# Second norm's columns by transposing transfers, the gate's logits a step later, and the routing work moved to the step boundary

**Trace summary.** The page is one execution under the profiler, slowest core; times in us unless marked ns, Lnnn a source line. Parts: engine busy times, 40 slices in busy tenths (PEclk is TensorE's granted clock), DMA queues, the critical chain, the costliest instruction groups (busy, mean ns, idle before and its releaser), DMA issues.

```text
span 1209.2 us, 31970 instructions
## 1 busy us (share of the span) xinstructions
PE 1158.7 (96%) x9446; PEld 873.7 (72%) x9446; DVE 971.5 (80%) x2516; ACT 805.1 (67%) x1867; POOL 841.6 (70%) x808
## 2 busy tenths in 40 slices
PE   6999999999999999979989999999999999999998
PEld 4777777777777777845545459999989999965555
DVE  5788998888888888888967777777676767779997
ACT  2566666666766666746545557777777777768887
POOL 4436776666677777678878737777777777776664
PEclk9999999999999999989999999999999999999999
DMA  7234444444444442234344325544544444449998
GB/s 215 66 120 122 124 125 135 135 135 130 124 139 141 135 146 71 88 101 109 106 123 124 93 47 108 89 96 94 95 92 96 89 97 96 89 85 195 203 198 171
DMA packets 208055, 143.51 MB, mean 119 GB/s; under 512 B 119036, under 2 KB 186745, under 8 KB 207892
## 3 DMA queue, kind: packets, MB, share of 16 engines
q1 hardware_dynamic: 166868, 93.93, 30.7%
q0 software_dynamic: 36992, 40.97, 15.7%
q10 hardware_dynamic: 4032, 6.57, 2.0%
HBM read 70.38 MB, written 55.96 MB: 104 GB/s over the span
## 4 chain that ended last, share of the span: by engine, by line
POOL 36%; issue 25%; PE 20%; SPq 7%; DVE 5%; ACT 3%; DMA 2%; POOLq 0%; ACTq 0%; DVEq 0%
POOL slots_dram L490 9%; POOL y_dram L1645 6%; POOL slots_dram L1634 6%; SPq L1575 4%; POOL rstd L531 4%; POOL rstd L537 3%; POOL slots_dram L500 3%; POOL emb L460 2%; PE bank L1394 2%; PE bank L1929 2%; PE bank L1396 2%; PE bank L1395 2%; SPq L1576 2%; POOL w_part_lo L480 2%; PE bank L1953 2%
## 5 line engine op out<-in xcount | busy, mean ns | idle before, releaser
L1645 POOL DMA_INDIRECT y_dram<-y_sb,y_row x244 | 269.8, 1106 | 97.5 <-issue 74.5
L1728 ACT ACTIVATE gel_all<-bank,b 128x256 f32<-128x256 f32 x488 | 191.4, 474 | 42.9 <-PE bank L1931 40.6
L1361 ACT ACTIVATE gel_all<-bank,b 128x458 f32<-128x458 f32 x256 | 154.5, 639 | 86.8 <-PE bank L1355 60.1
L1952 PE MATMUL bank<-w_part_hi,hid_all 128*128 x976 | 170.7, 219 | 0.0
L1954 PE MATMUL bank<-w_part_hi,hid_all 128*128 x976 | 169.7, 219 | 0.0
L1953 PE MATMUL bank<-w_part_lo,hid_all 128*128 x976 | 169.7, 219 | 0.0
L1850 DVE CAST hid_all<-gel_all 128x1024 f16<-128x1024 f32 x122 | 85.7, 703 | 98.9 <-ACT gel_all L1728 98.9
L490 POOL DMA_INDIRECT slots_dram<-row_bufs,slot_1st x128 | 131.5, 1027 | 40.7 <-issue 38.2
L1852 DVE TENSOR_TENSOR hid_all<-gel_all,hid_all 128x1024 f16<-128x1024 f32 x122 | 149.5, 1225 | 4.2
L1372 DVE TENSOR_TENSOR hid_all<-gel_all,hid_all 128x916 f16<-128x916 f32 x128 | 142.4, 1112 | 4.4
L1634 POOL DMA_INDIRECT slots_dram<-row_bufs,slot_2nd x96 | 118.2, 1231 | 29.9 <-issue 28.3
(11 more groups left out here) (193 smaller groups left out, 2997.6 us busy)
## 6 DMA issues: line engine op xcount, KB each, us to landing
xin<-in_xmain SPq DMA_DIRECT2D x32, 771.8 KB
x2r_dram<-row_bufs SPq DMA_DIRECT2D x32, 260.0 KB, 2.1
x2t_dram<-x2T SPq DMA_DIRECT2D x32, 229.0 KB, 2.7
x_cols<-x2t_dram ACTq DMA_DIRECT2D x28, 229.0 KB, 3.2
row_bufs<-x2r_dram SPq DMA_DIRECT2D x24, 260.0 KB, 2.9
stage<-in_ffn_w SPq DMA_DIRECT2D x20, 256.0 KB
xin<-in_xrest SPq DMA_DIRECT2D x32, 128.6 KB
y_dram<-y_sb,y_row POOLq DMA_INDIRECT x244
```

Source lines behind the costliest of these rows:

```text
L1361: act.activation(self.gel[:, f // 2 % 2, f % 2, :], self.up_dst(k, f), ACT.Gelu, bias=self.b1[:, f:f + 1]).then_inc(self.gel_ready, 1)
L1645: pool.indirect_dma_start(out=y_dram, in_=y_sb[:, s, c, :], in_offset=None, out_offset=bass.IndirectOffsetOnAxis(ap=y_row[:, s, c:c + 1], ...
L1728: act.activation(gel[:, s8 % 2, f, :], up_bank[s8 % 2][half][:, (f % 2) * TILE:(f % 2 + 1) * TILE], ACT.Gelu, bias=of_expert(b1, SHARED * ...
L1952: pe.matmul(part, h_hi, w2_hi, start=False, stop=False)
```

**Starting point.**

| | us |
|---|---|
| time, median of 3 runs (lowest to highest) | 1209.2 (1205.0 to 1209.6) |
| profiled execution: its time / its span | 1210.96 / 1209.2 |
| TensorE busy | 1158.7 (96%) |
| VectorE busy | 971.5 (80%) |
| GpSimd busy | 841.6 (70%) |
| ScalarE busy | 805.1 (67%) |

**Computes.**

```python
h = concat([tok_ref(x), txt_ref(x_txt)], axis=1)            # (64, 229, 128)
h = h + attn_ref(layernorm(h))      # uv = silu(xn @ uv_w); kernel = relu(q k^T + rel)^2; out = (u * (kernel v)) @ o_w
t = layernorm(h)                                            # the second norm
shared = gelu(t sw1^T + sb1) sw2^T, summed over 2 experts
logits = t @ gate_w.T + gate_b
top_v, top_i = top_k(softmax(logits), 2)
routed = sum over the 2 chosen experts of top_v * (gelu(t rw1^T + rb1) rw2^T + rb2)
out = h + shared + routed
```

**Patch.** The four transposes of the second norm and both copies of their result go. Instead the rows' 16-bit halves, which are written to `row_bufs` anyway, are turned by four transposing transfers from there into `x2T16`, with columns padded so that each transfer writes whole ones; the chunks of an image become 112 and 117 rows. The logits of pair i - 2 are taken in the middle of step i, instead of those of pair i - 1 at its end. `choose` moves to the end of the odd step on VectorE, `rank` behind the first matmuls of the even step on TensorE, `slots` to the front of the even step on VectorE. Behind the loop the pieces of shared-expert work are regrouped so that 3 shared pairs, not 2, are worked on around the last logits. The shared experts' first matmul reads the padded columns as two runs of 229.

```diff
-CHUNKS = ((0, 117), (117, 112))
+CHUNKS = ((0, 112), (112, 117))
+IMG_COLS = CHUNKS[1][0] + P
+PAIR_COLS = 2 * IMG_COLS
+TURN_ROWS = (CHUNKS[0][1], P)
...
 # sync
-            def store_x2(b, parity, buf):
-
+            def turn_x2(b, parity, buf):
+
+                if reaches(b, 2):
+                    sp.wait_ge(lg_done, b - 1)
+                    sp.wait_ge(t_out[parity], 8 * (b - parity))
                 sp.wait_ge(rows_ready, b + 1)
+                for img in range(2):
+                    for c, (at, _) in enumerate(CHUNKS):
+                        n, col = TURN_ROWS[c], img * IMG_COLS + at
+                        sp.dma_start(x2T16[:, parity, :, col:col + n], rows_16[0:n, buf, 2 * img + c, 0:2 * HID],
+                                     transpose=True).then_inc(x2_turned[parity], 16)
                 sp.dma_start(x2r_dram[b], rows_1st[:, buf]).then_inc(r_out[buf], 16)
-                sp.wait_ge(t_ready, b + 1)
+
+            def store_columns(b, parity):
+
+                sp.wait_ge(x2_turned[parity], 64 * (b // 2 + 1))
                 sp.dma_start(x2t_dram[b], x2T16[:, parity].bitcast(FP32).rearrange("p h n -> p (h n)")
                              ).then_inc(t_out[parity], 16)
...
+                if exists(i - 2):
+                    store_columns(i - 2, p)
                 if exists(i - 1):
-                    store_x2(i - 1, 1 - p, (q - 1) % 4)
+                    turn_x2(i - 1, 1 - p, (q - 1) % 4)
...
 # vector, step
+                if p == 0 and exists(i - 4):
+                    slots(j - 2, j % 2, 64 * ((j - 2) // 2))
                 if exists(i + 1):
                     residual(i + 1, 1 - p)
...
                 if exists(i - 1):
-                    x2_low(i - 1, 1 - p)
+                    halves_low(i - 1, (q - 1) % 4)
...
-                if exists(i - 1):
-                    top(i - 1, 1 - p)
-                if exists(i - 1):
-                    halves_low(i - 1, (q - 1) % 4)
-                if p == 0 and exists(i - 2):
-                    choose(j - 1)
+                if exists(i - 2):
+                    top(i - 2, p)
...
-                if p == 1 and exists(i - 3):
-                    slots(j - 1, (q // 2 + 1) % 2, 64 * ((j - 1) // 2) if isinstance(j, int) else 32 * j - (64 if q == 1 else 32))
                 if exists(i):
                     middle(i)
                     mid_variance(i)
...
                 if exists(i):
                     mid_shift(i)
+                if p == 1 and exists(i - 3):
+                    choose(j - 1)
...
 # scalar, step
                     second_norm(i - 1, (q - 1) % 4)
-                    if not drains(i):
-                        columns_hi(i - 1, 1 - p)
+                    halves_hi(i - 1, (q - 1) % 4)
...
 # tensor
             def logits(b, parity):
-                pe.wait_ge(t_ready, b + 1)
-
-                pe.wait_ge(hT_ready, min(b + 5, PAIRS) if isinstance(b, int) else b + 5)
+                pe.wait_ge(x2_turned[parity], 64 * (b // 2 + 1))
+
+                pe.wait_ge(hT_ready, min(b + 6, PAIRS))
...
                 if exists(i + 1):
                     uv(i + 1, 1 - p, 0)
+                if p == 0 and exists(i - 4) and not drains(i):
+                    rank(j - 2)
                 if exists(i):
                     av(i, 0)
...
                 if exists(i):
                     av(i, 1)
-                if exists(i - 1) and not drains(i):
-                    x2_columns(i - 1, (q - 1) % 4)
+                if exists(i - 2) and i != PAIRS - 2:
+                    logits(i - 2, p)
+                if i == PAIRS - 2:
+                    rank(j - 2)
...
                 if exists(i):
                     project(i, 1)
-                if p == 1 and exists(i - 3):
-                    rank(j - 1)
-                if exists(i - 1):
-                    logits(i - 1, 1 - p)
                 if exists(i + 1):
                     uv(i + 1, 1 - p, 3)
                     uv(i + 1, 1 - p, 4)
...
             project(b, 0)
-            x2_columns(b - 1, (b - 1) % ROW_BUFS)
             project(b, 1)
+            logits(b - 2, 1)
+            between(pe, 2)
             rank(GROUPS - 2)
+            between(pe, 3)
             logits(b - 1, 0)
-            between(pe, 2)
-            x2_columns(b, b % ROW_BUFS)
-            between(pe, 3)
+            between(pe, 4)
+            between(pe, 5)
+            between(pe, 6)
             logits(b, 1)
-            between(pe, 4)
+            between(pe, 7)
             rank(GROUPS - 1)
-            between(pe, 5)
+            between(pe, 8)
...
-        pe.matmul(dst, self.w_hi[:, w], self.x_cols[:, parity, 0, :], start=True, stop=False)
...
+        dst = dst.rearrange("p (i n) -> p i n", i=2)
+        hi, lo = (self.x_cols[:, parity, h, :].rearrange("p (i n) -> p i n", i=2)[:, :, 0:SEQ] for h in range(2))
+        pe.matmul(dst, self.w_hi[:, w], hi, start=True, stop=False)
```

More of the change, by code:

```diff
@@ L80 @@
 TINY = 1e-30
-Done = namedtuple("Done", "t_out r_out centred exps tagged again_out scattered ws_done top_kept slots_up mid_ready sil t_ready routed lg_read w_late b2_up")
+Done = namedtuple("Done", "t_out r_out centred exps tagged again_out scattered ws_done top_kept slots_up mid_ready sil routed lg_read w_late b2_up")
 class Own:
@@ L112, in build @@
           w_rel, uv_w, o_w, gamma, beta, g, res, gate_w, gate_b, ffn_w, ffn_b1, shared_b2, routed_b2, out):
-    x2t_dram = nc.dram_tensor("x2t_dram", [PAIRS, P, PAIR_SEQ], FP32).ap()
+    x2t_dram = nc.dram_tensor("x2t_dram", [PAIRS, P, PAIR_COLS], FP32).ap()
     x2r_dram = nc.dram_tensor("x2r_dram", [PAIRS, P, 4, ROW], FP32).ap()
@@ L135, in build @@
         shared_col = sbuf("shared_col", [P, SHARED])
-        x_cols = sbuf("x_cols", [P, 2, 2, PAIR_SEQ], FP16)
+        x_cols = sbuf("x_cols", [P, 2, 2, PAIR_COLS], FP16)
         row_bufs = sbuf("row_bufs", [P, ROW_BUFS, 4, ROW])
@@ L234, in embed_and_attend @@
         stage = sb("stage", [P, 4 * ROW])
-        x2T16 = sb("x2T16", [P, 2, 2, PAIR_SEQ], FP16)
+        x2T16 = sb("x2T16", [P, 2, 2, PAIR_COLS], FP16)
         token_1st = sb("token_1st", [P, NCH])
@@ L243, in embed_and_attend @@
         lgs = sb("lgs", [P, 4, EXPERTS])
-        mx8 = sb("mx8", [P, 4, 8])
+        mx8 = sb("mx8", [P, 2, 4, 8])
         mi8 = sb("mi8", [P, 2, 4, 8], U32)
@@ L286, in embed_and_attend @@
         uv_done, qk_done, av_done, o_done = sem("uv_done"), sem("qk_done"), sem("av_done"), sem("o_done")
-        tr3_done, lg_done = sem("tr3_done"), sem("lg_done")
+        lg_done = sem("lg_done")
+        x2_turned = [sem(f"x2_turned{n}") for n in range(2)]
         hT_ready, xn_ready, t_done, kern_ready = sem("hT_ready"), sem("xn_ready"), sem("t_done"), sem("kern_ready")
@@ L299, in embed_and_attend @@
         hash_set, esum1, esum_ready = sem("hash_set"), sem("esum1"), sem("esum_ready")
-        scaled_ready, residual_ready, t_hi, t_ready = (
-            sem("scaled_ready"), sem("residual_ready"), sem("t_hi"), sem("t_ready"))
+        scaled_ready, residual_ready = sem("scaled_ready"), sem("residual_ready")
         var_ready, rstd_ready, scl_ready, shift_ready = sem("var_ready"), sem("rstd_ready"), sem("scl_ready"), sem("shift_ready")
@@ L419, in sync @@
             step(PAIRS, 0, PAIRS // 2, 0)
+            step(PAIRS + 1, 1, PAIRS // 2, 1)
         def gpsimd(pool):
@@ L524, in keep_top @@
                 settle(pool)
-                pool.tensor_copy(top8[:, bass.ds(4 * b, 4), :], mx8[:, :, :]).then_inc(top_kept, 1)
+                pool.tensor_copy(top8[:, bass.ds(4 * b, 4), :], mx8[:, b % 2]).then_inc(top_kept, 1)
             def front_powers(n, parity):
@@ L544, in step @@
                     return
-                if i < PAIRS and exists(i - 2):
-                    keep_top(i - 2)
+                if exists(i - 3):
+                    keep_top(i - 3)
                 if exists(i - 4):
                     scatter_rows(i - 4, j - 2, q)
-                if i >= PAIRS and exists(i - 2):
-                    keep_top(i - 2)
                 if text_ahead:
@@ L752, in top @@
                 dve.wait_ge(lg_done, b + 1)
-                if not (isinstance(b, int) and b == 0):
-                    dve.wait_ge(top_kept, b)
+                if reaches(b, 2):
+                    dve.wait_ge(top_kept, b - 1)
                 dve.tensor_tensor(lgs[:, :, :], tokb_bank[:, LOGITS_AT:LOGITS_AT + 4 * EXPERTS].rearrange("p (c e) -> p c e", c=4),
@@ L760, in top @@
                 for c in range(4):
-                    dve.max(mx8[:, c, :], lgs[:, c, :]).then_inc(top_ready, 1)
+                    dve.max(mx8[:, parity, c, :], lgs[:, c, :]).then_inc(top_ready, 1)
                 dve.wait_ge(top_ready, 8 * b + 4)
@@ L764, in top @@
                 for c in range(4):
-                    dve.max_index(mi8[:, parity, c, :], mx8[:, c, :], lgs[:, c, :]).then_inc(top_ready, 1)
+                    dve.max_index(mi8[:, parity, c, :], mx8[:, parity, c, :], lgs[:, c, :]).then_inc(top_ready, 1)
```

(131 more changed lines are left out.)

9 lines of the change are left out of this document (removed).

**After the run.** New time over old: 1.0578, so slower.

| | before | after |
|---|---|---|
| time, median of 10 runs, us | 1207.3 (1205.0 to 1213.5) | 1278.1 (1273.3 to 1283.3) |
| ratio, 95% interval | | 1.0578 (1.0552 to 1.0604) |
| span of the profiled execution, us | 1209.2 | 1280.6 |
| TensorE busy, us (share of the span) | 1158.7 (96%) | 1169.9 (91%) |
| VectorE busy, us | 971.5 | 961.0 |

What follows compares the result with a forecast made beforehand. TensorE was taken to bound the loop over pairs, with VectorE a few microseconds behind. Terms of -21, +38, +18 (half believed in) and -4 gave about 31 us slower: 1238 us, range 1200 to 1266.

Steps and rivals of the forecast that it cites:

- The cause: At each even step's begin TensorE's ranking waits for the choice, which follows the middle norm's shift on VectorE; +38 us.
- The length of the wait: TensorE's stall at each of thirteen even-step begins: at least 2.2 us, 29 to 45 us in all, +38 in sum.
- The clock: If the clock falls after the new stalls, each costs 1 to 2 us more, 13 to 26; +18, half believed in.
- The savings: In the loop over pairs, four transposes per step off TensorE save 0.7 us a step, about 21 us.
- Behind the loop: At the loop's end the regrouped pieces may hide the 4.36 us wait for the choice and give 4 us back.
- The strongest other way: In the loop VectorE, rid of some work, reaches the choice before TensorE wants it; about 1186 us; no chance given.

**Why the prediction was wrong in size and right in direction.**

Forecast were 1238 us (1200 to 1266); measured are 1278 us. Slower was right, and so was the cause, but its size was not.

1. **The cause, right.** The ranking at the even step's begin waits for a choice that VectorE makes only after the middle norm of the odd step. In the trace after TensorE stands 59.3 us for it at 13 boundaries, and the lower clock behind them costs 29 us. The kernel before, changed only in where choice, ranking and slots stand, took 1288 us with a wait of 62 us, so this order alone makes a loss of 79 us, more than the net 71 us.

2. **The length of the wait, too small: the step that failed.** For TensorE's wait at the even step's begin the sum took 2.2 us as the least and about 2.9 us as the mean, 38 us at 13 boundaries. Measured are 3.5 to 6.8 us, 4.6 in the mean, 59.3 us in all. The estimate let VectorE begin the norm at or shortly after the projection's end and run it at its old 3.9 us. At the boundary at 315 us the time from the projection's end to the choice is 6.5 us: 0.9 us of lateness from the top-8 work ahead of the norm, 3.9 us of the norm, 0.5 us of the choice, and 1.2 us more in one small instruction, the variance, which took 1.40 instead of 0.17 us. Against these stand 2.1 us of TensorE's other work. In four late boundaries VectorE also waited 1.1 to 3.3 us for GpSimd's powers, which gives the longest waits of TensorE (5.8 and 6.8 us).

3. **The clock, sized too low.** The sum charged 18 us for the lower granted clock, from a range of 13 to 26 us (1 to 2 us at each boundary), and called that half believed in; half of the range would be 7 to 13 us, so the term doesn't follow from its own words. Every one of the 13 waits was followed by a slowed stretch, 2.2 us each, 29 us. Where 20 useless transposes were put into the wait, the clock's cost fell from 29 to 11 us and the kernel got 17 us faster. The Trainium skill, page "TensorE: Matmul & The Clock Gate", section "HAM oscillation — how this bites in real kernels", describes a loop in which a wait between groups of matmuls throttles TensorE, so that each group starts cold. The trace here agrees: granted clock 0.50 from 315.4 to 321.4 us, 1.00 on both sides further out.

4. **The savings, about right.** 21 us were expected for the four column transposes a step. The loop's balance (59.3 us of waits and 29 us of clock, of which 63.3 us show as a longer loop) gives 25 us of savings, including small waits that vanished in the stalls. Two steps without wait and clock are 29.6 us where the kernel before took 31.0 us, which is 0.7 us a step as forecast. But the savings can't be kept by themselves: with ranking and slots moved from the boundary to mid-step, two steps in the middle of the loop took 31.0 us again. There TensorE waited, mostly 1.2 us every second step, ahead of the logits: they share a bank with the patches just ahead of them, and VectorE had to read the patches first. The forecast had no such wait, and in the changed kernel, with its stalls at the boundary, it does not show.

5. **Behind the loop, wrong sign.** 4 us were to come back from the regrouped work. It gave back 1.8 us up to the last projection; after that 3.4 us were lost in the shared experts and 7.0 us in the routed tiles, where TensorE waited 14.1 us for tiles instead of 3.1 us. GpSimd issues its last second-copy scatter 7 us ahead of the first tile's matmul, against 13 us before, so the tiles start with less of a lead. In the kernel before with nothing but choice, ranking and slots moved to the boundary the lead is 13 us and the wait for tiles 3.4 us, so this loss comes with the other parts of the change; that the lead is the reason was read from the traces and not tested.

6. **The strongest other way, refuted.** It had VectorE, rid of a column copy, of the slots and of its wait for logits, reach the choice in time. VectorE did come earlier, 0.9 us behind the projection instead of 3.7 us, but the norm and the choice alone (4.4 us) are longer than the 2.1 us of work that TensorE has left after the projection, so no amount of idle time on VectorE helps.

The main cause of the 71 us: an order in which TensorE waits for VectorE's step end at every second boundary, 59.3 us of waiting plus 29 us of lower clock, less 25 us of savings in the loop, and 8 us more behind it. There were two more waits for VectorE behind the first, both on the bank that patches, ranking counts and logits share. With the choice put ahead of the norm the kernel took 1248 us, since the patches then waited 34.6 us for VectorE to read the ranking's counts out of the bank. With ranking and slots both in the middle of the step it took 1229 us, without either wait, but with 21.8 us of waiting ahead of the logits until VectorE had read the patches out of it. What is left above the kernel before is 21 us: 11 in the loop, where these waits use up the savings and GpSimd, which gets its slots later, holds back VectorE (31.2 us of waiting for the powers against 2.4 us), and 8 in the routed tiles. Letting GpSimd make the powers first changed the time by no more than the scatter of the runs, as the text rows then came late (14.9 us). Why the tiles start with less of a lead, and whether the traffic of the transposing transfers costs anything, stays open.

**What to carry to other kernels.**

When work moves on engines that run strictly in order, follow the chain from the last thing it needs to the first thing that needs it, and set it against what the waiting engine has left to do in between; busy shares say nothing about it. Count a wait of TensorE together with the slowed work behind it: the waits here, 3.5 to 6.8 us, brought 2.2 us each on top. And look for the next waits on the same path: a bank shared by several jobs (here patches, ranking counts and logits) lets each wait until VectorE has read the one before. Here mending the wait of 59.3 us for the choice brought up one of 34.6 us on that bank, and moving the ranking away as well one of 21.8 us.

**What the runs showed of the hardware.**

An instruction of 128x4 values on VectorE took 1.40 us instead of 0.17 us while GpSimd subtracted 128x512 values. VectorE and GpSimd in the trace after:

```profile
311.97 1.40 DVE L751 TENSOR_SCALAR var<-mv 128x4 f32<-128x4 f32 x1
...
312.17 1.17 POOL L497 TENSOR_TENSOR w_part_lo<-stage,w_part_hi 128x512 f16<-128x512 f32 x1
```

The one ends at 313.37 us, the other at 313.34 us. At nine of the 13 boundaries it took 0.66 to 1.40 us, and each time it ended 0.03 to 0.04 us after this subtraction of GpSimd's; in the kernel before it never took more than 0.38 us. The Trainium skill, page "SBUF — State Buffer", section "SBUF: two separate sides", says that VectorE and GpSimd share a pair of ports under a lock, which a VectorE instruction takes in a two-port mode or with two inputs in SBUF, and that the loser waits for the other's whole instruction. The ends that coincide agree with this, and in six of the nine cases GpSimd's instruction had begun 0.5 us earlier. In the other three, this one among them, the recorded start of the VectorE instruction lies 0.1 to 0.2 us ahead of GpSimd's, so who took the lock first can't be read from it. The trace doesn't show in which mode the VectorE instruction ran, and no run isolated the effect.
